# Output weights split one row ahead: first rows ahead of the split of values, short second rows with them, long second rows two units at a time

## The edit

The operations are the same; `split_wo_hi` (ACT) and `split_wo_lo` (DVE) stand at other places of their engine's list, and on DVE two neighbours move with them.

- Units of a **first row** are split at the end of the step before (`row_units(n + 1, 0)`, behind the taking of the second row), ahead of the split of values; those of step 0 ahead of the loop.
- Units of a **short second row** (2 units) are split at the start of the same step (`ahead_units(n)`), where those of the first row stood.
- Units of the two **long second rows** (steps 10 and 11) are split two at a time (`late_units`): two right behind `probs_hi` and `probs_lo`, two behind `exponentials` on ACT, and on DVE between the two calls of `accumulate`.
- On DVE `split_m_lo` piece 3 moves behind both calls of `accumulate` in the last step of pairs 0 to 2 (steps 3, 7 and 11).

```diff
--- before.py
+++ after.py
@@ -257,6 +257,23 @@
         if turn[0] == "V" and turn[5] == 0:
             out.append(((turn[1] * KC + turn[2]) * 2 + turn[3]) * 2 + turn[4])
     return out
+
+
+def row_units(n, part):
+
+    return wo_units(WOVEN.get((n, part), ()))
+
+
+def ahead_units(n):
+
+    units = row_units(n, 1)
+    return units if len(units) <= WO_RING // 2 else []
+
+
+def late_units(n, half):
+
+    units = row_units(n, 1)
+    return units[2 * half:2 * half + 2] if len(units) > WO_RING // 2 else []
 
 
 ACT_TURN, DVE_TURN = {}, {}
@@ -1373,36 +1390,38 @@
                             split_wo_hi(unit)
                 else:
                     products_out([turn])
+            for unit in row_units(0, 0):
+                split_wo_hi(unit)
             for n in range(NS + 2):
                 i, t = divmod(n, T)
                 soon = token_step(n + 1)
                 if soon and soon[2] == 0:
                     root(ln1(soon[1]) if soon[0] == "L1" else ln2(soon[1]))
-                for unit in wo_units(WOVEN.get((n, 0), ())):
+                for unit in ahead_units(n):
                     split_wo_hi(unit)
                 products_out(WOVEN.get((n, 0), ()))
 
                 ahead = t == T - 1 and i + 1 < NI
-                units = wo_units(WOVEN.get((n, 1), ()))
-                long_row = len(units) > WO_RING // 2
-                for unit in units if not long_row else ():
-                    split_wo_hi(unit)
                 if ahead:
                     split_m_hi(i + 1, 0)
                     split_m_hi(i + 1, 1)
                 if 1 <= n <= NS:
                     probs_hi(n - 1)
+                for unit in late_units(n, 0):
+                    split_wo_hi(unit)
                 if ahead:
                     split_m_hi(i + 1, 2)
                 if n < NS:
                     exponentials(n)
+                for unit in late_units(n, 1):
+                    split_wo_hi(unit)
                 if ahead:
                     split_m_hi(i + 1, 3)
-                for unit in units if long_row else ():
-                    split_wo_hi(unit)
                 if token_step(n):
                     tokens_hi(*token_step(n))
                 products_out(WOVEN.get((n, 1), ()))
+                for unit in row_units(n + 1, 0):
+                    split_wo_hi(unit)
                 if t == 1 and i < NI:
                     for half in range(2):
                         for piece in range(2):
@@ -1773,6 +1792,8 @@
                             split_wo_lo(unit)
                 else:
                     products_out([turn])
+            for unit in row_units(0, 0):
+                split_wo_lo(unit)
             for n in range(NS + 2):
                 b, at_step = divmod(n, SG * T)
                 i, t = divmod(n, T)
@@ -1783,25 +1804,23 @@
                 soon = token_step(n + 1)
                 if soon and soon[2] == 0:
                     inverse_roots(ln1(soon[1]) if soon[0] == "L1" else ln2(soon[1]))
-                for unit in wo_units(WOVEN.get((n, 0), ())):
+                for unit in ahead_units(n):
                     split_wo_lo(unit)
                 if n < NS:
                     softmax_start(n)
                 products_out(WOVEN.get((n, 0), ()))
-                units = wo_units(WOVEN.get((n, 1), ()))
-                long_row = len(units) > WO_RING // 2
-                for unit in units if not long_row else ():
-                    split_wo_lo(unit)
                 if ahead and i + 1 < SG:
                     split_m_lo(i + 1, 0)
                     split_m_lo(i + 1, 1)
                 if 1 <= n <= NS:
                     probs_lo(n - 1)
+                for unit in late_units(n, 0):
+                    split_wo_lo(unit)
                 if ahead:
                     split_m_lo(i + 1, 2)
                 if n < NS:
                     softmax_end(n)
-                if ahead:
+                if ahead and i + 1 >= SG:
                     split_m_lo(i + 1, 3)
                 if token_step(n) and token_step(n)[0] == "L1":
                     tokens_lo(*token_step(n)[1:])
@@ -1809,10 +1828,15 @@
                     split_right_lo(3)
                 if n >= 2:
                     accumulate(n - 2, 0)
+                for unit in late_units(n, 1):
+                    split_wo_lo(unit)
+                if n >= 2:
                     accumulate(n - 2, 1)
-                for unit in units if long_row else ():
+                if ahead and i + 1 < SG:
+                    split_m_lo(i + 1, 3)
+                products_out(WOVEN.get((n, 1), ()))
+                for unit in row_units(n + 1, 0):
                     split_wo_lo(unit)
-                products_out(WOVEN.get((n, 1), ()))
                 if t == 1 and i < NI:
                     for half in range(2):
                         for piece in range(2):
```

## The program it belongs to

```
x = x + jnp.tanh(g_xattn[0]) * _L0_xattn_ref(_layernorm(x, axis=-1), ctx_4096, ...Wq, bq, Wkv, bkv, Wo, bo)
x = x + jnp.tanh(g_ffn[0]) * _L0_ffn_ref(_layernorm(x, axis=-1), w12, b12, w3, b3)
...
q = (query @ Wq + bq)              # 32 heads of 128
k_, v_ = jnp.split(kv @ Wkv + bkv, 2, axis=-1)
attn = jax.nn.softmax(q k^T * scale)
return (attn v) @ Wo + bo
```

## Baseline

| | us |
|---|---|
| median of 3 runs | 1509.05 |
| lowest, highest | 1508.06, 1509.84 |
| the profiled execution's own time | 1507.86 |
| its span in the profile | 1506.1 |
| PE busy | 1478.5 (98% of the span) |
| DVE, ACT, POOL busy | 1057.9, 684.2, 324.7 |

### One profiled run, no edit

The page is one execution under the profiler, slowest core; times in us unless marked ns, Lnnn a source line. Parts: engine busy times, 40 slices in busy tenths (PEclk is TensorE's granted clock), DMA queues, the critical chain, the costliest instruction groups (busy, mean ns, idle before and its releaser), DMA issues. The chain is left out here.

```text
span 1506.1 us, 19337 instructions
## 1 busy us (share of the span) xinstructions
PE 1478.5 (98%) x6944; PEld 1230.8 (82%) x6944; DVE 1057.9 (70%) x1615; ACT 684.2 (45%) x1086; POOL 324.7 (22%) x380
## 2 busy tenths in 40 slices
PE   9998999999899999999999999999999999999999
PEld 9977878777788888888888888887887788888887
DVE  5556556656688677886778867777776876687664
ACT  5676546546644343443434434335543643363221
POOL 1433323232322422114221132200032024200000
PEclk9999999999999999999999999999999999999999
DMA  9787766576562544337563365414255635485443
GB/s 365 260 284 265 249 203 236 190 248 212 187 210 65 189 170 152 95 81 186 168 156 87 88 182 156 118 56 196 84 188 189 222 124 196 141 296 173 164 165 112
DMA packets 170221, 267.74 MB, mean 178 GB/s; under 512 B 24976, under 2 KB 93712, under 8 KB 167824
## 3 DMA queue, kind: packets, MB, share of 16 engines
q1 hardware_dynamic: 124272, 170.03, 36.8%
q0 software_dynamic: 24064, 79.71, 14.5%
q10 hardware_dynamic: 21792, 16.78, 3.4%
HBM read 169.97 MB, written 96.50 MB: 177 GB/s over the span
## 5 line engine op out<-in xcount | busy, mean ns | idle before, releaser
L993 PE MATMUL ps_o<-v_hi,pt_hi 128*128 128x512 f32 x512 | 205.5, 401 | 1.7 <-ACT m_stage L1238 1.2
L993 PE MATMUL ps_s<-m_hi,x_hi 128*128 128x512 f32 x512 | 201.0, 393 | 0.0
L995 PE MATMUL ps_o<-v_hi,pt_lo 128*128 128x512 f32 x512 | 200.1, 391 | 0.0
L995 PE MATMUL ps_s<-m_hi,x_lo 128*128 128x512 f32 x512 | 199.5, 390 | 0.0
L994 PE MATMUL ps_o<-v_lo,pt_hi 128*128 128x512 f32 x512 | 199.4, 390 | 0.0
L994 PE MATMUL ps_s<-m_lo,x_hi 128*128 128x512 f32 x512 | 199.2, 389 | 0.0
L1315 ACT ACTIVATE pt_hi<-ps_t 128x512 fp32r<-128x512 f32 x64 | 38.1, 595 | 233.8 <-PE ps_t L1094 233.8
L1728 DVE TENSOR_TENSOR l_lo<-l_raw,l_hi 128x512 fp32r<-128x512 f32 x168 | 126.3, 797 | 0.0
L1664 DVE TENSOR_TENSOR probs<-ps_s,sbias 128x512 f32<-128x512 f32 x64 | 44.1, 689 | 112.4 <-PE ps_s L995 67.3
L993 PE MATMUL ps_o<-r_hi,l_hi 128*128 128x512 f32 x288 | 112.8, 392 | 4.8 <-DVE l_lo L1728 1.7
L1697 DVE SCALAR_TENSOR_TENSOR acc<-ps_o,tanh_g,acc 128x512 f32<-128x512 f32 x128 | 93.0, 746 | 34.2 <-PE ps_o L995 34.2
(11 more groups left out here) (211 smaller groups left out, 3137.7 us busy)
## 6 DMA issues: line engine op xcount, KB each, us to landing
v_scratch<-v_stage POOLq DMA_DIRECT2D x96, 256.0 KB, 4.2
m_scratch<-m_stage POOLq DMA_DIRECT2D x96, 192.0 KB, 5.0
r_raw<-r_scratch SPq DMA_DIRECT2D x18, 1024.0 KB, 8.5
wo_raw<-wo SPq DMA_DIRECT2D x64, 256.0 KB, 3.2
m_raw<-m_scratch SPq DMA_DIRECT2D x64, 256.0 KB
v_raw<-v_scratch SPq DMA_DIRECT2D x16, 1024.0 KB
l_raw<-w SPq DMA_DIRECT2D x64, 256.0 KB, 3.8
wq_ring<-wq_t SPq DMA_DIRECT2D x48, 256.0 KB, 5.2
```

The lines of the kernel that those rows point to most:

```text
L993: pe.matmul(ps, w_hi_ap, m_hi_ap, start=first, stop=False, skip_group_check=resumed)
L995: return pe.matmul(ps, w_lo_ap, m_hi_ap, start=False, stop=final, skip_group_check=resumed)
```

## A guess before measuring

PE was taken to bound the kernel, its idle time in steps 0 to 11 being what could be gained. Eight terms summed to 13.35 us, so 1509.05 - 13.35 = 1495.7 us, range 1492.7 to 1500.

## Timing with the edit

Change in run time: -0.75%.

The changed kernel takes 1497.08 us, the median of 4 runs (1496.83 to 1499.08); the kernel before, in 4 runs, took 1508.78. The ratio is 0.9925, 95% interval 0.9908 to 0.9942. The prediction was 1495.7, with 1492.7 to 1500.0 as its range. The profiled execution took 1496.83 with a span of 1494.9; I had expected 1494.5 for an execution like the one profiled before.

A forecast was written before the change was run, and what follows sets the result against it.

The forecast's parts named there:

- PE's idle time in steps 0 to 11: From 100 to 412 us PE idles 16.71 us; only this can be gained, and it was to fall to about 5.
- Steps 0, 1, 2, 3, 6 and 7: PE's waits ahead of V turns there shrink or go: gains of 1.3, 1.2, 0.9, 1.14, 0.8 and 1.14 us.
- First row of step 10: PE's whole 1.56 us wait ahead of the first V turn goes, gaining 1.8 us; later v_lo costs nothing.
- Second row of step 10: All units are split by the time each V turn needs them, so the wait of 1.49 us goes: 1.7 us.
- Step 11: The second row's 4.40 us wait breaks into pieces of about 1.2 us, the clock stays up: 3.35 us gained.
- the bound from below: Smallest gain: five bank waits each 0.5 us longer and a clock fall in step 11 (1.5): 9.4 us, 1499.7.
- B: Rival: waits move to the stage tiles, as stores of v_stage land late, 0.7 us at eight places: 1501.3, 17%.
- C: Rival: banks are free earlier than replayed, so 3 us of the remaining 4.4 us of bank waits go: 1492.7, 12%.
- D: Rival: no change, as the time gained comes back behind 412 us: 1509, 4%.
- E: Rival: slower, as splits moved forward wait for their load and hold up ACT and DVE behind them: 1512, 3%.
- sign of being wrong: Waits on wo_raw at ACT or DVE in the profile after were named as showing the prediction wrong.
- the contention weighed there: Moved wo_lo on DVE might lose 2.2 us each to GpSimd reading SBUF, cutting the gain to 9.0; rows said nothing.

The follow-up runs named there:

- the run of the late units: The kernel before with only the long second rows split two units at a time and the last m_lo piece behind both accumulations: 1501.39 us.
- the three altered kernels that kept these waits with the clock up: The run of the late units (1501.39 us), two and two (1496.92 us in its first run) and all four behind the values (1497.38 us).
- all four behind the values: The changed kernel with all four units of step 10's first row split behind the values again, as in the kernel before: 1497.38 us, ratio 0.9926.
- two and two: The changed kernel with two units of step 10's first row split ahead of the values and two behind: 1496.92 us, later median 1495.89, ratio 0.9916.
- the first three parts alone: The kernel before with one edit each: last m_lo piece behind both accumulations, 1504.88 us; short second rows split early, 1506.66; first rows ahead of the values, 1506.64.

## Afterwards

### Why the prediction was right, and where its sum was off

The measured gain of 11.7 us lies in the range, and six of the eight steps came as summed. That the time ends only 1.4 us over the forecast is in part luck: steps 10 and 11 gave 3.0 us less than summed in the profiled execution, and the medians differ by 1.3 us more than its steps do, which may lie in the two ends and in executions whose clock stayed up.

- **PE's idle time in steps 0 to 11 is what the change can give.** Right: all but 0.8 us of the gain lies there, and that 0.8 is the variation outside.
- **Steps 0, 1, 2, 3, 6 and 7**: 6.5 predicted, 6.49 measured, and each part by itself gives its own steps. The way to price a wait, bracket plus 0.23 less what is late next, held to 0.15 us. In steps 3 and 7 the remnant is 0.47 as said; in step 1 the next late is ACT's `m_stage`, 0.40. The reading that the waits of 1.6 us cause no fall of the clock was right, but its reason wasn't: a mean of 0.99 over 312 us would leave room for two falls of 3.4 us at half clock (0.989). That from 100 to 402 us the mean is 1.00 in the kernel before, where one fall would give 0.994, shows it.
- **First row of step 10**: mis-sized, 1.8 predicted, nothing measured. The failed step is "`attend` needs it only behind 24 products ..., so this costs nothing". I looked for who reads `v_lo`, and forgot who waits until `v_lo` has read: ACT's take of the first V product into `v_raw`. The 2.5 us of delay that I did price went through this wait. In steps 2 and 6 the same order costs nothing. In step 2 ACT waits for `v_lo` as well, 0.95 us, and PE doesn't; that this is for the row's four V turns instead of eight is argued, no run tried it.
- **Second row of step 10**: 1.7 predicted, 1.72 measured in the run of the late units.
- **Step 11**: 3.35 predicted, 2.06 measured with the clock down, and 3.3 in the three altered kernels that kept these waits with the clock up. The replay of DVE was right; the failed step is "with the clock staying up, because PE now idles in pieces of about 1.2 us instead of 4.40". The pieces were right (1.21 and 0.93, and 0.10 for the third), the conclusion wrong: the clock falls behind them in some executions and stays up in others. A fall was priced at nothing in the sum; it costs 1.2 us, where the bound from below had 1.5.
- **The rivals.** B, waits that move to the stage tiles, named the right kind of place, on the wrong ground: the wait on `v_stage` is no store's landing, and costs one row 0.99 + 0.22 + 2 x 0.23 = 1.7 us, not eight rows 0.7. C went the other way. B's growing waits for stores to land showed on DVE and ACT and cost PE nothing. Of D nothing showed: behind step 12 the shift was kept to 0.04 us. Of E the first half showed, ACT's waits for the load in steps 0, 4 and 8, but not its price: the landing of `wo_raw` has a median of 3.2 us as before and 5.4 at most, and E's own reckoning had it decide only from about 8. So waits on `wo_raw` by themselves were the wrong sign of being wrong; that PE waits behind them would have been the right one. `wo_lo` took 0.686 us on average (56 in the stretch), no slower than before, so the contention weighed there did not come.

### What to carry to other kernels

When a step is moved ahead of another, ask of the one that is now late both who reads its result and who waits to write over its input: the second is easily missed, and here it ate a whole term. An order that is right for rows of four turns can be neutral for a row of eight; split the row (two ahead, two behind) before giving it up. And where PE still idles in two pieces of about a microsecond close together, as here, put the clock's fall into the sum as a term with a chance, not as nothing.

### What the runs showed of the hardware that was not expected

The granted clock fell to 0.50 for about 3.4 us at two waits of 1.21 and 0.93 us with one V turn between them, in three profiled executions (both of the changed kernel, one of all four behind the values), and stayed at 1.00 at the same waits in four (two and two twice, all behind once, late units with the `m_lo` piece once). So one program did either; it cost 1.21 us. At the single waits of 4.40 us (the kernel before and the first three parts alone) and of 2.43 it fell in each of the five executions profiled, and in the two whose waits were all of 0.51 us or less in step 11 it did not. In the three it began 0.2 to 0.4 us behind the end of the second wait. What tells the executions with the same waits apart is open; no run tried it.
